# The mask of a per-node maximum in a graph attention kernel: added by TensorE in PSUM instead of by VectorE in a combined operation

## The edit

The mask is kept as 0 and 1; the multiplication by -1e30 in the gate pass and its wait go. A constant matrix `neg_ident` (bf16, the identity times -1e30) is made once. At the head of each of the three groups of `fill_slots` one matmul multiplies it with the mask of the group, each element read three times (504, 504 and 168 columns), and writes to the PSUM bank; the 24-column matmuls of the group then accumulate onto it. The wait for the mask moves from VectorE to TensorE. In `take_max` the combined operation (add the mask, reduce to the maximum, take in the old maximum) becomes a plain reduction to the maximum and, after a wait for it, an operation on one element per partition that takes the larger of it and the old one.

```diff
-        topped = Rows("row_maximum", 1, "vector")
+        topped = Rows("row_maximum", 2, "vector")
...
-        slots_told = Rows("gate_slots_told", 1, "vector")
...
+        neg_ident = sb(ctx, "neg_ident", [P, P], BF16)
...
+                    v(lambda e: e.tensor_scalar(neg_ident[:, :], ident[:, :], -BIG, None, ALU.mult)),
...
-                            e.tensor_tensor(slots_g[:, 1], slot, counted[:, NB:2 * NB].unsqueeze(2).broadcast_to([P, NB, KS]), ALU.is_ge).then_inc(slots_told.sem, 1)
-                            until_row(slots_told, k)
-                            e.tensor_scalar(slots_g[:, 1], slots_g[:, 1], -BIG, None, ALU.mult).then_inc(slots_made.sem, 1)
+                            e.tensor_tensor(slots_g[:, 1], slot, counted[:, NB:2 * NB].unsqueeze(2).broadcast_to([P, NB, KS]), ALU.is_ge).then_inc(slots_made.sem, 1)
...
                             e.wait_ge(folded.sem, nth(folded, 1, back + 1))
+                            loaded(s_slots[par(back)], back)
                         loaded(s_hots[par(back)][i], back)
                         e.wait_ge(placed.sem, nth(placed, i + 1, back))
                         n = n_trio(i)
+                        e.matmul(bank(6)[:, 0:n * SLOTS], neg_ident[:, :],
+                                 slots[:, par(back), 1, trio(i), :].rearrange("p c k -> p (c k)").unsqueeze(2).broadcast_to([P, n * KS, 3]), start=True, stop=False)
                         for j in range(n):
                             c = 3 * GC * i + j
                             last = e.matmul(bank(6)[:, j * SLOTS:(j + 1) * SLOTS], hs[:, par(back), c // GC, c % GC, :],
-                                            placed_s[:, c, :, :].rearrange("p k j -> p (k j)"), start=True, stop=True)
+                                            placed_s[:, c, :, :].rearrange("p k j -> p (k j)"), start=False, stop=j == n - 1)
...
                             e.wait_ge(slots_added.sem, nth(slots_added, 3, back))
-                            loaded(s_slots[par(back)], back)
-                            e.tensor_tensor_reduce(slot_sum[:, :], slot_sum[:, :], slots[:, par(back), 1, :, :].rearrange("p c k -> p (c k)"),
-                                                   1.0, SMAX[:, sl(b - back)], ALU.add, ALU.max, top[:, 0:1]).then_inc(topped.sem, 1)
+                            e.tensor_reduce(top[:, 3:4], slot_sum[:, :], AX.X, ALU.max).then_inc(topped.sem, 1)
+                            e.wait_ge(topped.sem, nth(topped, 1, back))
+                            e.tensor_tensor(top[:, 0:1], top[:, 3:4], SMAX[:, sl(b - back)], ALU.max).then_inc(topped.sem, 1)
...
-                        e.wait_ge(topped.sem, nth(topped, 1, back))
+                        e.wait_ge(topped.sem, nth(topped, 2, back))
```

## The computation

```python
h = _ln(h + agg / tot[:, None], gn, bn)          # after a gate pass over all edges
for i in range(L):
    Q = _ln(h @ Wq[i], gq[i], bq[i])
    K = _ln(h @ Wk[i], gk[i], bk[i])
    qi = Q[src]
    kj = K[dst]
    score = (qi * kj).sum(-1) + 0.1 * (edge_attr * qi[:, :RBF]).sum(-1) + logm[dst]
    smax = jax.ops.segment_max(score, src, num_segments=N)
    es = jnp.exp(jnp.minimum(score - smax[src], 20.0))
    denom = jax.ops.segment_sum(es, src, num_segments=N)
    alpha = es / (denom[src] + 1e-10)
    m = h[dst] @ Wm[i]
    aggi = jax.ops.segment_sum(alpha[:, None] * m, src, num_segments=N)
    ...
```

## The kernel as it stood

| | |
|---|---|
| time, median of 3 runs | 9752.55 us (9748.35 to 9775.84) |
| the profiled execution | 9748.35 us, span 9746.6 us |
| TensorE matmul, busy | 7836.2 us (80%), 155339 instructions |
| VectorE, busy | 6212.5 us (64%), 16043 instructions |
| ScalarE, busy | 5100.7 us (52%), 15184 instructions |
| GpSimd, busy | 6243.4 us (64%), 7484 instructions |
| `take_max` on VectorE (line 1714) | 196 times, 5016 to 8825 us |
| `gate_pass`, the operation at line 1349 | 49 times, 2939 to 4869 us |
| last piece of the chain of waits | matmuls of line 1979, from 9577 us |

### One profiled run, no edit

The page is one execution under the profiler, slowest core; times in us unless marked ns, Lnnn a source line. Parts: engine busy times, 40 slices in busy tenths (PEclk is TensorE's granted clock), DMA queues, the critical chain, the costliest instruction groups (busy, mean ns, idle before and its releaser), DMA issues. The chain is left out here.

```text
span 9746.6 us, 370180 instructions
## 1 busy us (share of the span) xinstructions
PE 7836.2 (80%) x155339; PEld 7304.9 (75%) x155339; DVE 6212.5 (64%) x16043; ACT 5100.7 (52%) x15184; POOL 6243.4 (64%) x7484
## 2 busy tenths in 40 slices
PE   7566666666628888888869997999799979997999
PEld 6455555555527777777769996999699969996999
DVE  6455555555537777777777776777677767774111
ACT  0122222222217777777758775888588857773000
POOL 0477777777736666666648885888488858882000
PEclk9677777777759999999979997999799979997999
DMA  8412121212115555555537663676367636663655
GB/s 350 179 43 48 43 48 43 48 43 48 38 59 175 176 175 175 175 175 175 166 127 228 220 210 114 224 225 220 106 220 228 222 102 223 220 220 142 256 242 214
DMA packets 691353, 1546.22 MB, mean 159 GB/s; under 512 B 152061, under 2 KB 455461, under 8 KB 672540
## 3 DMA queue, kind: packets, MB, share of 16 engines
q1 hardware_dynamic: 587283, 1446.12, 43.5%
q0 software_dynamic: 102400, 76.26, 3.9%
HBM read 1102.83 MB, written 417.48 MB: 156 GB/s over the span
## 5 line engine op out<-in xcount | busy, mean ns | idle before, releaser
L772 POOL DMA_INDIRECT edge_records<-rec_out,slot_i x1600 | 1929.0, 1206 | 821.4 <-issue 821.4
L1776 ACT ACTIVATE vals<-carry_h,weight 128x49 f32<-128x49 f32 x9604 | 2321.2, 326 | 6.4
L1616 PE MATMUL psum<-TT,hd_t 128*128 128x97 bf16 x28812 | 1520.4, 209 | 164.0 <-DMA hs_t<-one_hots 119.3
L1616 PEld LDWEIGHTS psum<-TT,hd_t 128*128 128x128 fp8e4 x28812 | 1357.8, 98 | 183.5 <-issue 177.5
L1821 POOL TENSOR_TENSOR vals<-vals 128x343 f32<-128x343 f32 x1372 | 1060.7, 773 | 92.9
L715 ACT COPY one_bsT<-psum 49x500 f32<-49x500 f32 x400 | 207.9, 568 | 1656.8 <-PE psum L698 1656.8
L1816 POOL TENSOR_TENSOR vals<-vals 128x343 f32<-128x343 f32 x1372 | 1042.4, 760 | 5.3 <-ACT vals L1776 5.3
L694 PE MATMUL psum<-ident,key 125*125 125x125 bf16 x1600 | 350.0, 307 | 831.0 <-DVE base L746 772.3
L1619 PE MATMUL psum<-ts,hs_t 128*128 128x49 bf16 x28812 | 973.8, 185 | 25.6 <-issue 24.8
L1681 DVE SCALAR_TENSOR_TENSOR xks<-recs,psum 128x343 f32<-128x343 f32 x1372 | 695.5, 507 | 448.7 <-PE psum L1619 428.9
L694 PEld LDWEIGHTS psum<-ident,key 125*125 125x125 bf16 x1600 | 319.2, 215 | 858.6 <-issue 858.6
(11 more groups left out here) (336 smaller groups left out, 18035.2 us busy)
## 6 DMA issues: line engine op xcount, KB each, us to landing
AJ<-adjacency SPq DMA_DIRECT2D x35, 5488.0 KB, 16.9
recs<-attributes SPq DMA_DIRECT2D x196, 686.0 KB, 5.7
hs<-one_hots SPq DMA_DIRECT2D x392, 336.0 KB, 3.0
one_hots<-hots SPq DMA_DIRECT2D x343, 336.0 KB, 5.0
edge_records<-HA SPq DMA_DIRECT2D x49, 2278.5 KB, 49.0
recs_g<-edge_records SPq DMA_DIRECT2D x49, 2278.5 KB, 9.9
recs<-attributes SPq DMA_DIRECT2D x196, 514.5 KB, 3.7
hd_t<-one_hots SPq DMA_DIRECT2D x196, 448.0 KB, 4.5
```

Of the source, the lines that this page charges most:

```text
L772: e.indirect_dma_start(REC[:, :], bass.IndirectOffsetOnAxis(ap=slot_i[:, i % 4, s:s + 1], axis=0), rec_out[:, (i // 2) % 4, s, i % 2, :], ...
L1616: e.matmul(D(g, c), hd_t[:, p, g, c, :], TD[:, k, g * GC + c, :], start=k == 0, stop=k == 2)
L1776: last = e.activation(vals[:, c, 0, :], carry_h[:, par(back), c, :], ACT.Copy, scale=weight[:, par(back), c:c + 1])
```

## Measured

Slower: a run takes 0.65% more time than it did.

The changed kernel took 9833.64 us (median of 4 runs, 9819.56 to 9838.24), the kernel before in the same rounds 9764.19 us. The ratio is 1.0065, with a 95% interval of 1.0046 to 1.0086: slower by 0.65%, about 63 us (45 to 84); the two medians as they stand lie 69 us apart. The profiled executions lie further apart, spans of 9746.6 and 9844.7 us: that of the kernel before was the shortest of its four, and that of the changed kernel is some 12 us over its median.

The account below looks back on a forecast made before the run. The prediction took TensorE's stream of matmuls to set the attention rows: 9752.55 + 93 (added matmuls) - 5 (gate pass) - 15 (idle time) = 9826 us, 8 times in 10 between 9785 and 9862.

Parts of the forecast that it names:

- TensorE sets the rows, and what is added to it counts nearly in full: Attention rows, about 18 us each: TensorE's stream of matmuls sets the row, so three added matmuls per row count nearly in full.
- The price of the matmuls: Attention rows on TensorE: 504 columns take about 202 ns, 168 about 72; 0.476 us per row, 93 us over 196 rows.
- What TensorE's idle 5% swallows: Attention rows: TensorE's idle time, about 0.9 us a row, may take in some 15 us of the added work.
- The rival reading of this: Attention rows, from the experiments: VectorE's shorter reduction gave 48 us back; matmuls alone would take about 9880 us; no chance given.
- The other rival: Attention rows, from the experiments: half of any addition disappears; mask matmuls twice would take about 9895 us; no chance given.
- VectorE's part: Attention rows: the 748 ns operation becomes a reduction near 560 ns, a wait and a one-element operation; about even, 0.
- The gate pass: Gate pass: 49 operations of 262 ns leave VectorE, 13 us; TensorE is busier there, so only 5 us are counted.

## Review

### Why the prediction was right: TensorE's added matmuls set the sum, with two terms off in opposite directions

The main cause of the measured slowdown, 0.65% or some 63 us, is the three mask matmuls that each of the 196 attention rows adds to TensorE. With these alone added to the kernel before (zero weights, everything else as it was) the time rose by 0.69% (0.55 to 0.83); without them the changed kernel took 0.26% less than the kernel before. The rest of the change carries none of the slowdown. The wait for the mask, now in front of these matmuls, costs nothing that shows: for transfers TensorE waited 5.2 us in all (4 times) at the first of them, and 6.6 us (4 times) at the same place before.

**TensorE sets the rows, and what is added to it counts nearly in full.** Right in kind; of the first addition about three fifths counted, of a second three quarters. It was read from TensorE's busy share of 662 in 700 us, against 544 for VectorE and 584 for GpSimd. After the change its busy time over four passes of 48 row periods went from 3132 to 3257 us and the passes from 3346 to 3422 us; GpSimd's went from 2763 to 2752 us. A second set of the same matmuls added another 121 us of busy time and 99 us of passes.

**The price of the matmuls, forecast as 93 us.** Undersized: 0.65 us a row, about 127 us over 196 rows. The forecast took the neighbours' 0.385 ns per further column, and so 202 ns for 504 columns and 72 for 168. The timeline shows 280 ns and 90 to 100. What costs the time is the read of the moving operand (the one whose columns stream through the array), which takes each mask element three times over. With 504 contiguous elements in its place the same matmul takes 210 ns, with 168 it takes 70, and the time falls by 0.29% against the changed kernel. The Trainium skill, "TensorE: Matmul & The Clock Gate" (Wait — 56ns, not 53.3ns?), gives 215.7 ns from start to start for 512 columns at the full clock; the contiguous one at 210 ns for 504, at a granted clock of 1.00, agrees with it, the one that repeats each element does not. The remaining 8 ns between 202 and 210 come from the slope: it was drawn from a group of 49 columns, whose matmuls start 26 ns apart, hardly more than those of 3 columns (25 ns). Why the repeated read costs a third more wasn't tried; the runs show only that it does, and that neither the accumulation nor the change of weights is behind it. The contiguous read was of another tile, so the tile itself is not ruled out.

**What TensorE's idle 5% swallows, forecast as 15 us.** Undersized too: about 48 us, give or take the scatter of single traces. TensorE's idle time in the passes was 211 to 228 us in the four traces without mask matmuls (219 on average) and 165 and 177 us in the two with them (171). That is why a price a quarter too low still gave nearly the right sum: one term was 34 us too small and the other 33, and that they cancel is luck. Two kinds of wait shrank. Those for a transfer were 28 to 33 us in the four traces without mask matmuls and 15 and 17 in the two with them; a longer row that hides more of each transfer would do that, but with the contiguous mask matmuls they were 27, so this part isn't shown. Those that the profile names "issue" were 155 to 181 us without the matmuls, 130 and 140 with them and, with the matmuls twice, 110. They look like this in the kernel before: seven matmuls of one group, with no semaphore among them, break off after three.

```profile
5510.37 0.19 PEld L1634 LDWEIGHTS psum<-placed_s,hs 128*128 128x128 fp8e4 x3
5511.14 0.17 PEld L1634 LDWEIGHTS psum<-placed_s,hs 128*128 128x128 fp8e4 x4 [0.57 <-issue]
```

The likeliest reason is the supply of instructions. The profile's page counts 1240 packets of 16 KB on the instruction queue, and the trace has 668 of them in the four passes, about 3.5 a row. Of the 298 places in the passes of the kernel before where two matmuls start over 0.35 us apart, 63% end 1.2 to 1.6 us after the end of such a packet, where 8% would by chance (counted at random times); in the changed kernel it is 74% of 241 against 8%, and in all eight traces 62 to 76%. A matmul of 504 columns is one instruction, or two with its weight load, and would give the supply 0.28 us in which nearly none is used. The Trainium skill, "Runtime: NRT & Kernel Launch" (Instruction fetch mechanics), says that instructions are refilled in blocks of 16 KiB, 256 instructions, and that crossing a block is mostly hidden. By that, an estimate, the 441 matmuls and 441 weight loads of a row before are 3.4 blocks, beside the 3.5 packets counted. If the "issue" waits are such crossings, they are hidden for about two thirds of the blocks, as there were 234 waits for 668 packets. The link is a coincidence in time, not an experiment: no run changed the number of instructions alone.

The rival reading of this, that VectorE's shorter chain gave the time back, fell: the idle time shrank as well with VectorE's combined operation kept, and with the two plain operations alone the time was 0.02% less (0.12% less to 0.07% more). The other rival, that the row is paced by the loop over the engines, would have hidden half of a second set as well; it cost 91 us of its 121 us of busy time, three quarters.

**VectorE's part, forecast as 0.** Right: 748 + 81 ns became 561 + 170 ns, and that alone changed nothing measurable. The reduction came out at the forecast 560 ns. The 748 ns are a mean of two cases: the combined operation took 627 ns in the 56 rows in which GpSimd executed nothing beside it, and 796 on average (up to 1219) in the other 140; the plain reduction took 560 to 563 ns in all 196.

**The gate pass, forecast as 5 us less.** The direction was right, the size probably too small. Its span is 12 us shorter on average of the five traces without the multiplication (1950 to 1961 us) than of the three with it (1961 to 1969 us), 0.24 us a row of the 0.262 us taken away. With this part of the change alone the time fell by 9 us, with an interval of 0 to 19. So the busier TensorE, 1708 against 1449 of 2000 us, likely did not hide all of VectorE's work there. Once a row TensorE waits for VectorE's `counted`, 1.3 us each time (the line below, of the kernel before), so VectorE is at times on the path of a row. That wait was 58 to 61 us in all in the traces with the multiplication and 55 to 58 in those without, which is 3 of the 12 us; where the rest lies isn't shown.

```profile
PE psum L1267 <- DVE counted L1341: 60.3, 48, 2.0
```

**The sum.** Forecast: 93 - 15 - 5 = 73 us. Measured parts: about 127 for the matmuls, 48 less for idle time filled, 12 less for the gate pass: 67 us, against 63 (45 to 84) in the time. The parts are from traces that scatter by some 20 us, so the match is closer than they allow. The forecast of 9826 us was 8 us under the measured 9834, and as a ratio it was 0.75% against 0.65%; that it came so near is in part the luck of the two terms that cancelled.

### What to carry to other kernels

Where one engine is busy 95% of a stage, price what is added to it, and take the price from a row with the same access pattern, not only the same width: here the same 504 columns cost 210 ns when read in order and 280 ns with each element read three times. Moving work from an engine with slack to the one that sets the pace lost time here, and the shorter operation left behind gave none back. And subtract what the idle gaps take in, here about two fifths of the first addition and a quarter of the next: that the engine is idle in 5% of the time doesn't say how much, and the parts of that idle time have to be looked at one by one.

### What the runs showed of the hardware

- A matmul of 504 bf16 columns takes 210 ns from start to start when its moving operand is contiguous and 280 ns when each element is read three times in a row; of 168 columns, 70 and 90 to 100 ns (granted clock 1.00). Matmuls of 49, 24 and 3 columns start 26, 25 and 25 ns apart.
- TensorE stands still within a group of matmuls that waits for nothing: 234 such waits, 155 us in all, in four passes of the kernel before. Of TensorE's pauses over 0.35 us in the passes, 63% end 1.2 to 1.6 us after a 16 KB instruction packet. There are fewer "issue" waits, the more time the matmuls take per instruction: 234 to 253 without mask matmuls, 228 with contiguous ones, 201 and 204 with those that repeat each element, 156 with these twice.
- VectorE's combined add and maximum over 392 elements with its read of the result (748 + 81 ns) takes 98 ns more than the plain reduction with a one-element maximum behind it (561 + 170 ns), though it reads twice the data. It takes 627 ns while GpSimd executes nothing and 796 on average beside a GpSimd instruction; the plain reduction takes 561 ns either way (111 of 196 were beside one).
